# Splitting the row-by-row fetches of a graph network's message phase between two DMA-issuing engines

## What was changed

The last tile of a full chunk is fetched row by row in three chunks of four (45 chunks instead of 30). SyncE issues rows 0 to 87; ScalarE issues the other 40, ten behind the softplus of each of the chunk's four steps. `z` has three PSUM buffers instead of two, and the mask one instead of two, so it is spread for the next chunk after this chunk's scan. The second layer keeps its 128 rows on SyncE.

```diff
-FETCHED1 = [k for k in range(CHUNKS) if k % 2 and SIZES[k] == K]
+ZSTEPS = -(-K // (2 * GROUP))
+FETCHED1 = [k for k in range(CHUNKS) if k % 4 and SIZES[k] == K]
+BY_SYNC = 88
+BY_SCALAR = (P - BY_SYNC) // ZSTEPS
...
-def fetch_rows(nc, sp, at, row, table, tile, landed):
+def fetch_rows(nc, eng, engine, at, row, first, end, table, tile, landed):
...
-    for p0 in range(0, P, ROWS_AT_ONCE):
+    for p0 in range(first, end, ROWS_AT_ONCE):
         _, starts = nc.values_load_multi_w_load_instructions(
-            at[row:row + 1, p0:p0 + ROWS_AT_ONCE], engines=[mybir.EngineType.SP], min_val=0, max_val=(NODES_PAD - 1) * size,
+            at[row:row + 1, p0:min(p0 + ROWS_AT_ONCE, end)], engines=[engine], min_val=0, max_val=(NODES_PAD - 1) * size,
...
-            sp.dma_start(tile[p:p + 1, :].bitcast(mybir.dt.uint8), by_byte[:, bass.ds(start, size)]).then_inc(landed, 16)
+            eng.dma_start(tile[p:p + 1, :].bitcast(mybir.dt.uint8), by_byte[:, bass.ds(start, size)]).then_inc(landed, 16)
...
-        z = [pb(f"z{q}", [P, GC]) for q in range(2)]
+        z = [pb(f"z{q}", [P, GC]) for q in range(3)]
...
-        mask = [pb(f"mask1_{q}", [P, BANK]) for q in range(2)]
+        mask = pb("mask1", [P, BANK])
...
-                fetch_rows(nc, sp, m.row_at1, i, d.h1_tab, g[k % 2][:, SIZES[k] - 1, :], s.fetched1_in[k % 2])
+                fetch_rows(nc, sp, mybir.EngineType.SP, m.row_at1, i, 0, BY_SYNC, d.h1_tab, g[k % 2][:, SIZES[k] - 1, :], s.fetched1_in[k % 2])
...
-                if n >= 2:
-                    pe.wait_ge(s.sp_ready, n - 1)
+                if n >= 3:
+                    pe.wait_ge(s.sp_ready, n - 2)
...
             def after_scan(k):
+                if k + 1 < CHUNKS:
+                    spread_mask(k + 1)
                 to_rows(k)
...
             def spread_mask(k):
-                if k >= 2:
-                    act.wait_ge(s.scan1_ready, 4 * (k - 1))
+                if k:
+                    act.wait_ge(s.scan1_ready, 4 * k)
...
             for n, (k, zi, _) in enumerate(STEPS):
                 softplus(n)
-                if zi == 0:
-                    spread_mask(k)
+                if k in FETCHED1:
+                    if k >= 2:
+                        act.wait_ge(s.msg_ready, GROUP_AT[k - 1])
+                    p0 = BY_SYNC + zi * BY_SCALAR
+                    fetch_rows(nc, act, mybir.EngineType.Activation, m.row_at1, FETCHED1.index(k), p0, p0 + BY_SCALAR, d.h1_tab,
+                               g[k % 2][:, SIZES[k] - 1, :], s.fetched1_in[k % 2])
                 if n == STEP_AT[k + 1] - 1 and k + 2 < CHUNKS:
                     load_rbf(k + 2)
```

More of the change, by code:

```diff
@@ L377, in sum_phase @@
         run_of = lambda k: by_channel(run, k)
-        mask_of = lambda k: by_channel(mask[k % 2], k, C // 4)
+        mask_of = lambda k: by_channel(mask, k, C // 4)
         block = ctx.enter_context(nc.Block(no_gpsimd_drain=True))
@@ L419, in first_layer @@
                     pe.wait_ge(s.rbf_in[k % 2], 16 * (k // 2 + 1))
-                if n >= 2:
-                    pe.wait_ge(s.sp_ready, n - 1)
+                if n >= 3:
+                    pe.wait_ge(s.sp_ready, n - 2)
                 for h in range(2):
                     col = h * SIZES[k] // 2 * P + zi * GC
-                    last = nc.tensor.matmul(z[n % 2][h * C:(h + 1) * C, 0:count * P], m.w1h[:, :], rbf[k % 2][:, col:col + count * P],
+                    last = nc.tensor.matmul(z[n % 3][h * C:(h + 1) * C, 0:count * P], m.w1h[:, :], rbf[k % 2][:, col:col + count * P],
                                             start=True, stop=True)
@@ L513, in spread_mask @@
             def spread_mask(k):
-                if k >= 2:
-                    act.wait_ge(s.scan1_ready, 4 * (k - 1))
-                if k < 2 or SIZES[k] != SIZES[k - 2]:
+                if k:
+                    act.wait_ge(s.scan1_ready, 4 * k)
+                if k == 0 or SIZES[k] != SIZES[k - 1]:
                     nc.scalar.copy(mask_of(k)[:, :, 0:1], zeros[:, 0:C // 4].unsqueeze(2)).then_inc(s.mask1_zero, 1)
@@ L540, in _ @@
             act.wait_ge(s.prepared, 1)
+            act.wait_ge(s.row_at_ready, 2)
+            spread_mask(0)
             for n, (k, zi, _) in enumerate(STEPS):
                 softplus(n)
-                if zi == 0:
-                    spread_mask(k)
+                if k in FETCHED1:
[4 more added lines that the diff above has]
+                               g[k % 2][:, SIZES[k] - 1, :], s.fetched1_in[k % 2])
                 if n == STEP_AT[k + 1] - 1 and k + 2 < CHUNKS:
@@ L605, in clamp @@
                 cols = STEPS[n][2] * P
-                nc.vector.tensor_scalar(zc[n % 2][:, 0:cols], z[n % 2][:, 0:cols], m.b1h[:, 0:1], 14.0, ALU.add, ALU.min).then_inc(s.z_clamped, 1)
+                nc.vector.tensor_scalar(zc[n % 2][:, 0:cols], z[n % 3][:, 0:cols], m.b1h[:, 0:1], 14.0, ALU.add, ALU.min).then_inc(s.z_clamped, 1)
             def softplus_max(n):
@@ L614, in softplus_max @@
                 col, cols = zi * GC, count * P
-                nc.vector.scalar_tensor_tensor(soft[k % 2][:, col:col + cols], z[n % 2][:, 0:cols], m.b1h[:, 0:1], lg[n % 2][:, 0:cols],
+                nc.vector.scalar_tensor_tensor(soft[k % 2][:, col:col + cols], z[n % 3][:, 0:cols], m.b1h[:, 0:1], lg[n % 2][:, 0:cols],
                                                ALU.add, ALU.max).then_inc(s.sp_ready, 1)
@@ L938, in _ @@
                     sp.wait_ge(s.q_ready, BLOCKS * (k - G2 + 1))
-                fetch_rows(nc, sp, m.row_at2, i, d.tab2, g[k % G2][:, K2 - 1, :], s.fetched2_in[k % G2])
+                fetch_rows(nc, sp, mybir.EngineType.SP, m.row_at2, i, 0, P, d.tab2, g[k % G2][:, K2 - 1, :], s.fetched2_in[k % G2])
             sp.wait_ge(s.max_stored, 16 * CHUNKS2)
```

## The program it belongs to

```python
h = jnp.maximum(_layernorm(x, axis=-1), 0.0)
# first layer
w = softplus_b05(rbf @ W1 + b1) @ W2 + b2      # softplus_b05(x) = 2*log1p(exp(x/2)), x itself if x/2 > 14
m = h[src] * w + (edge_f @ W3 + b3)
x = x + jax.ops.segment_sum(m, dst, num_segments=N)
# second layer: attention over the same edges (segment max, exp, sums), not touched
```

## Baseline

| | before |
|---|---|
| median of 3 runs | 4236.2 us (4227.97 to 4238.16) |
| the profiled execution's own time, its span | 4232.41 us, 4230.4 us |
| busy in the span: PE, DVE, ACT, POOL | 54%, 64%, 41%, 74% |
| 1000 to 1400 us: PE, DVE, ACT, POOL busy | 293.50, 202.74, 104.74, 302.57 us |
| the same: granted TensorE clock, share of the DMA engines | 0.63, 0.50 |
| GpSimd's gathers in the message phase | 1582, busy 1502.1 us, first at 27.2 us, last at 2010.5 us |

### Profiler output for the unedited kernel

The page is one execution under the profiler, slowest core; times in us unless marked ns, Lnnn a source line. Parts: engine busy times, 40 slices in busy tenths (PEclk is TensorE's granted clock), DMA queues, the critical chain, the costliest instruction groups (busy, mean ns, idle before and its releaser), DMA issues. The chain is left out here.

```text
span 4230.4 us, 41991 instructions
## 1 busy us (share of the span) xinstructions
PE 2267.0 (54%) x6940; PEld 1196.1 (28%) x6940; DVE 2704.2 (64%) x4190; ACT 1722.0 (41%) x1956; POOL 3151.6 (74%) x3324
## 2 busy tenths in 40 slices
PE   4777777767777777676623333333333333333345
PEld 2434344434434444343611111111111111111123
DVE  6545544545554554454547778777787778877896
ACT  2222222222222222222225556655565556655572
POOL 5777777777777777777777777777777777777775
PEclk8656666666666566666556666665666656656666
DMA  5454454455445445444124444444444444444452
GB/s 180 153 171 161 148 174 163 149 164 173 148 159 178 148 156 181 149 155 148 55 82 157 153 169 170 160 153 157 169 164 160 146 169 169 160 157 152 162 179 85
DMA packets 194922, 654.37 MB, mean 155 GB/s; under 512 B 72994, under 2 KB 78169, under 8 KB 180188
## 3 DMA queue, kind: packets, MB, share of 16 engines
q10 hardware_dynamic: 69641, 476.37, 30.2%
q0 software_dynamic: 106080, 162.38, 15.6%
q1 hardware_dynamic: 18931, 12.95, 1.0%
HBM read 379.26 MB, written 272.16 MB: 154 GB/s over the span
## 5 line engine op out<-in xcount | busy, mean ns | idle before, releaser
L405 POOL DMA_INDIRECT h_src<-h_tab,sources x1582 | 1502.1, 950 | 507.1 <-issue 472.7
L956 POOL DMA_INDIRECT fetched<-tab,sources x1575 | 1488.6, 945 | 480.4 <-issue 480.1
L1256 PE MATMUL zb_ps<-fetched,ident 128*128 128x496 f32 (+7 forms) x440 | 407.9, 1018 | 1021.8 <-DMA fetched<-tab,sources 1021.8
L439 PE MATMUL hw<-w_twice,soft 128*128 128x128 f32 x1612 | 525.4, 425 | 548.2 <-DVE msg L630 544.2
L606 DVE TENSOR_SCALAR zc<-z,b1h 128x512 f32<-128x512 f32 x248 | 161.3, 650 | 862.5 <-PE z L424 860.8
L439 PEld LDWEIGHTS hw<-w_twice,soft 128*128 128x128 f32 x1612 | 381.5, 292 | 921.8 <-issue 894.0
L509 ACT ACTIVATE lg<-zc 128x512 f32<-128x512 f32 x248 | 136.3, 550 | 1203.7 <-DVE zc L606 1070.0
L1121 DVE TENSOR_TENSOR_SCAN units<-mask,zb_ps 128x512 f32<-128x512 f32 (+7 forms) x220 | 255.7, 1162 | 402.4 <-PE zb_ps L1256 386.5
L441 PE MATMUL hw<-w_twice,edge 128*128 128x128 f32 x1612 | 469.5, 390 | 0.0
L1249 PE MATMUL zb_ps<-units,ident 128*128 128x496 f32 (+7 forms) x440 | 314.1, 807 | 244.3 <-DVE pw_ps L1125 238.8
L998 ACT ACTIVATE wt<-wt 128x496 f32<-128x496 f32 (+7 forms) x220 | 131.2, 596 | 766.3 <-DVE wt L1124 761.5
(11 more groups left out here) (221 smaller groups left out, 3359.1 us busy)
## 6 DMA issues: line engine op xcount, KB each, us to landing
rbf<-in_rbf_t ACTq DMA_DIRECT2D x61, 1664.0 KB
s<-rows ACTq DMA_DIRECT2D x48, 1984.0 KB, 7.0
h_src<-h_tab SPq DMA_DIRECT2D x3840, 0.2 KB
fetched<-tab SPq DMA_DIRECT2D x3712, 0.5 KB
edge<-in_ef_t ACTq DMA_DIRECT2D x61, 832.0 KB, 7.6
s<-rows ACTq DMA_DIRECT2D x61, 832.0 KB, 4.6
v<-zeros ACTq DMA_DIRECT2D x61, 832.0 KB
vin<-v ACTq DMA_DIRECT2D x48, 992.0 KB
```

Of the source, the lines that this page charges most:

```text
L405: nc.gpsimd.indirect_dma_start(g[k % 2][:, t, :], None, d.h1_tab, bass.IndirectOffsetOnAxis(m.sources[:, edge_at:edge_at + 1], 0)).then_in ...
L439: nc.tensor.matmul(out[:, at:at + P], soft[k % 2][:, col:col + P], m.w2_twice[:, :], start=(r == 0), stop=False, skip_group_check=True)
L956: nc.gpsimd.indirect_dma_start(g[k % G2][:, t, :], None, d.tab2, bass.IndirectOffsetOnAxis(m.sources[:, edge_at:edge_at + 1], 0)).then_inc ...
L1256: nc.tensor.matmul(out[:, :, 1:], m.ident[:, :], g[k % G2][:, 0:SIZES2[k], c].rearrange("p t c -> p c t"), start=False, stop=True, skip_gr ...
```

## Expected

GpSimd's gathers were taken to set the pace in the message phase: 15 fewer at 1.25 us save 18.8 us, less 3 to 4 us for late rows, so 4236 - 15 = 4221 us, range 4207 to 4256 us.

## Measured

Change in run time: +0.53%.

The changed kernel took 4258.2 us (median of 6 runs, 4251.6 to 4268.79) where the kernel before took 4237.59 us: ratio 1.0053, 95% interval 1.0041 to 1.0066. It is slower by 20.6 us, where 16 us less was forecast. The profiled execution took 4259.75 us, its span 4257.9 us.

A forecast was written before the change was run, and what follows sets the result against it.

The forecast's parts named there:

- 15 gathers fewer are worth 18.8 us on the path: GpSimd in the message phase: 15 gathers fewer at 1.25 us a row tile take 18.8 us off the path.
- SyncE's 88 rows in three chunks of four fit: SyncE's queue: 88 rows take 40.5 us a chunk, 121 us for three of four chunks, against 126 us for four.
- The 3 to 4 us taken off for late rows: Whole kernel: 3 to 4 us of the gathers' 18.8 us gain deducted because rows may land late.
- ScalarE gets 28 us of work in a fetched chunk, at most 33, and most of it hides: ScalarE's queue: 40 rows, about 17.5 us, beside some 11 us of other work; most hides in gaps between softplus pairs.
- the term for ScalarE's rows: ScalarE in a fetched chunk: 40 rows at SyncE's price of 0.44 us a row, about 17.5 us.
- the forecast's own upper figure of 33 us: ScalarE's work in a fetched chunk: at most 33 us, with slow index loads, in three chunks of four.
- the loop put at 30.5 us a chunk: Loop of VectorE, TensorE and ScalarE: about 30.5 us a chunk by itself, below GpSimd's 31.6 us after the change.
- If a row costs ScalarE about 0.6 us, the chunk takes 35 us and the kernel 4350 us: Strongest way to slower, on ScalarE: 3 us a chunk over before in 45 chunks; chance of slower overall 0.23.
- The third PSUM buffer does nothing: First layer's `z` buffers: a third should do nothing, because TensorE's order holds the first layer back anyway.
- The single mask does nothing, as it has a whole chunk to be ready: Mask buffer in PSUM: one instead of two should do nothing, since a mask has a whole chunk to be ready.

## Review

### Why the prediction was wrong

The forecast was 4221 us, faster by some 16 us; measured were 4258.2 us against 4237.59 us, ratio 1.0053 (1.0041 to 1.0066). **The main cause: ScalarE's loads of row indices into registers, 11.1 us in each fetched chunk, filled its in-order queue, so that its softplus came late and the loop of VectorE, TensorE and ScalarE, at 32.6 us a chunk, took over the pace from GpSimd's 31.6 us.** With 40 rows still issued in each such chunk, but from ten indices loaded once ahead of the loop, the kernel took 4207.94 us against 4227.69 us for the kernel before, measured beside it: ratio 0.9954, the full gain. With the right 40 rows behind three loads of 4.7 us in all, it took 4208.21 us, the same gain. A second cause, on top of the first, is where ScalarE copies the mask (below).

- *15 gathers fewer are worth 18.8 us on the path.* Right. With ScalarE's rows left out and all else of the change in place, the kernel was 18 us faster than before (4209.71 against 4227.69 us), with a chunk at 31.41 us.
- *SyncE's 88 rows in three chunks of four fit.* Right. With ScalarE's rows left out, a chunk took 31.41 us, GpSimd's pace, and SyncE's queue still waited for free buffers 47.8 us of 1200 us, the 5 us in four chunks that the forecast left it. The 3 to 4 us taken off for late rows were not needed: with the indices loaded once the kernel gained 19.8 us, no less than the gathers' 18.8 us.
- *ScalarE gets 28 us of work in a fetched chunk, at most 33, and most of it hides.* This step failed, in the term for ScalarE's rows. It put 40 rows at SyncE's price of 0.44 us a row, index loads included, 17.5 us; measured were 13.8 us of issues and 11.1 us of loads, 24.9 us. From one row to the next ScalarE needed what SyncE needed, 0.33 and 0.32 us. But SyncE loads 32 indices at once in about 2.2 us, while ScalarE paid four loads of ten at 1.5, 2.4, 1.2 and 6.1 us. With the other 10.7 us, and 2.2 us of the loads running beside logarithms, that is 33.5 us, above GpSimd's 31.6 us, as the forecast's own upper figure of 33 us was. Nothing was left to hide in: in 25 of 36 fetched chunks (of chunks 8 to 56) ScalarE had no hole over 0.7 us. VectorE waited for logarithms 72.5 us in 1200 us, against 6.4 us before, and the loop put at 30.5 us a chunk needed 32.6 us.
- *If a row costs ScalarE about 0.6 us, the chunk takes 35 us and the kernel 4350 us.* The condition came true, (13.8 + 11.1) / 40 = 0.62 us a row, and so did the chunk: on ScalarE, from first exponential to first exponential, a fetched one took 35.4 us in the mean. The price was too high, because it let nothing be made good in every fourth chunk. That one has no rows and took 24.2 us, so the mean of four is 32.6 us and the kernel 4258.2 us.
- *The third PSUM buffer does nothing.* Right: with two buffers the changed kernel stood at 1.0067 (1.0053 to 1.0080), with three at 1.0053 (1.0041 to 1.0066).
- *The single mask does nothing, as it has a whole chunk to be ready.* Wrong where ScalarE's queue is full. With only its copy of 0.5 us moved back behind a chunk's first softplus, the loss fell from 0.53% to 0.11% (1.0002 to 1.0020): with the four loads but the copy at its old place, the change was about level. With the indices loaded once, the copy in its new place left the full gain. How the place costs time is not shown: moved back, the copy still stood in a stretch without a gap, and VectorE's waits for logarithms fell only from 72.5 to 67.3 us in 1200 us.

The Trainium skill, page DMA: Bandwidth & Descriptors, section Issuing engines are not separate DMA queues, says that issuing from several engines saves only the issuing engine's own time, usually small beside the transfer. The trace agrees that this time is what moved with the rows, and beside a chunk it was not small: 13.8 us of issues, with 11.1 us of index loads in front of them, in a chunk of 32 us.

### What to carry to other kernels

Before DMA issues with register addresses go to an engine that also computes, count everything its queue must execute for them: the loads of the addresses, not only the issues, and at the place where they stand. Load few and long groups of indices, away in time from bulk issues, those of other engines too: the same 40 rows behind three loads of 16, 12 and 12, none right behind the bulk stores, turned 0.5% slower into 0.5% faster. And in a queue that has hardly a gap left, measure the place even of a copy of half a microsecond: moving one took the loss from 0.53% to 0.11%.

### What the runs showed of the hardware

- The time of an index load goes by more than its length. On ScalarE ten 4-byte indices took 1.17 us where the first lies on a 16-byte boundary (row 108 of the list) and at least 2.35 us where it doesn't (row 98), in every chunk; twelve on a boundary took 0.96 us, less than ten, and SyncE's loads of mostly 32 had a median of 2.17 us. No run changed the boundary alone, so that it is the reason rests on these durations. The Trainium skill, page Runtime: NRT & Kernel Launch, section Instruction fetch mechanics, puts a register load at about 200 ns a register; here, from SBUF, it was 238 ns off the boundary, but 117 and 80 ns on it and 68 ns for SyncE's 32, so the measurement decides.
- Right behind ScalarE's three bulk issues (the store of rows, the edge load, the zero fill) its index load took 6.1 us in the mean, while row transfers without a load went out at the same place with no delay. A load on another engine is held up as well. In the kernel before, SyncE's queue issues nothing but single rows in this phase; of its 120 index loads, 22 took 3.9 to 8.2 us, and each of these began at most 5.7 us behind the issue of ScalarE's store or had it fall within the load. The other 98 took 3.4 us at most, and each began over 6 us behind it. Why a load waits there stays open.

```profile
L133 SPq TENSOR_LOAD <-row_at x236: 2027/2177/8227, 31.6 to 3957.7; - x118
```

The line is that of SyncE's loads in the kernel before, both layers (count, ns least/median/most).
